# Attention ten slots behind the search, with the maxima transposed ahead of the slot's scores

**Profile.** The page is one execution under the profiler, slowest core; times in us unless marked ns, Lnnn a source line. Parts: engine busy times, 40 slices in busy tenths (PEclk is TensorE's granted clock), DMA queues, the critical chain, the costliest instruction groups (busy, mean ns, idle before and its releaser), DMA issues.

```text
span 274.6 us, 3825 instructions; the slowest of 8 cores (270.3 to 274.6 us)
## 1 busy us (share of the span) xinstructions
PE 265.8 (97%) x1325; PEld 94.8 (35%) x1327; DVE 196.3 (71%) x423; ACT 168.2 (61%) x330; POOL 55.2 (20%) x75
## 2 busy tenths in 40 slices
PE   6999999999999999999999999999999999999993
PEld 2334345433232332322332322332334232266461
DVE  3674446698988888888899898889895343446732
ACT  2274444577677786776677776676777777604610
POOL 9643302290760200120020021002033000002000
PEclk9995555999999999999999999999999999999967
DMA  6312544410245164100000010000001000000101
GB/s 134 76 57 60 144 134 125 120 56 0 74 145 155 62 160 104 42 3 2 0 2 6 0 41 4 0 0 4 5 0 41 4 0 0 0 2 0 58 29 38
DMA packets 8249, 12.96 MB, mean 47 GB/s; under 512 B 3368, under 2 KB 5288, under 8 KB 7792
## 3 DMA queue, kind: packets, MB, share of 16 engines
q1 hardware_dynamic: 8000, 12.54, 17.3%
q10 hardware_dynamic: 224, 0.11, 0.2%
HBM read 9.30 MB, written 3.19 MB: 46 GB/s over the span
## 4 chain that ended last, share of the span: by engine, by line
PE 94%; DVE 2%; DMA 1%; issue 0%; ACT 0%
PE ps L769 23%; PE ps L729 22%; PE ps L744 18%; PE ps L685 5%; PE ps L574 4%; PE ps L583 3%; PE ps L593 2%; PE ps L841 2%; PE ps L547 2%; PE ps L563 2%; PE ps L651 2%; PE ps L604 2%; PE ps L662 1%; PE ps L618 1%; DMA X<-in_x 1%; PE ps L644 1%
## 5 line engine op out<-in xcount | busy, mean ns | idle before, releaser
L1018 ACT ACTIVATE probs<-ps 128x512 f32<-128x512 f32 x256 | 132.6, 600 | 43.0 <-PE ps L729 43.0
L1314 DVE TENSOR_REDUCE hm<-ps 128x1 f32<-128x512 f32 x224 | 139.6, 682 | 22.0 <-PE ps L744 21.8
L729 PE MATMUL ps<-Qs,Ks 111*128 111x512 bf16 x256 | 94.0, 381 | 0.9 <-ACT qkf L923 0.7
L744 PE MATMUL ps<-Ks,Qs 108*128 108x512 bf16 x224 | 85.8, 388 | 0.2 <-DVE hm L1314 0.2
L769 PE MATMUL ps<-probs,V 128*32 128x512 f32 x512 | 68.2, 605 | 0.0
L729 PEld LDWEIGHTS ps<-Qs,Ks 111*128 111x128 bf16 x256 | 24.4, 98 | 68.1 <-ACT probs L1018 43.8
L744 PEld LDWEIGHTS ps<-Ks,Qs 108*128 108x128 bf16 x224 | 22.2, 99 | 28.9 <-DVE hm L1314 15.2
L1435 POOL TENSOR_TENSOR mparts<-mts,ones 16x128 bf16<-16x128 f32 x16 | 6.2, 390 | 124.8 <-ACT mts L930 124.2
L583 PE MATMUL ps<-den,on 12*128 12x512 f32 x32 | 18.7, 1025 | 0.0
L769 PEld LDWEIGHTS ps<-probs,V 128*32 128x32 f32 x512 | 10.1, 108 | 24.3 <-ACT probs L1018 23.2
L1160 DVE CUSTOM_DVE_ANT_0 probs<-ps,probs 128x512 f32<-128x512 f32 x16 | 10.7, 689 | 9.8 <-PE ps L583 9.8
(11 more groups left out here) (133 smaller groups left out, 201.2 us busy)
## 6 DMA issues: line engine op xcount, KB each, us to landing
Ks<-k_scratch SPq DMA_DIRECT2D x12, 288.0 KB
Qs<-q_scratch SPq DMA_DIRECT2D x24, 144.0 KB
k_scratch<-parts_all SPq DMA_DIRECT2D x6, 192.0 KB, 3.0
q_scratch<-parts_all SPq DMA_DIRECT2D x3, 288.0 KB, 3.1
X<-in_x SPq DMA_DIRECT2D x4, 192.0 KB, 4.8
den<-r_scratch SPq DMA_DIRECT2D x3, 256.0 KB
out<-res SPq DMA_DIRECT2D x3, 192.0 KB, 2.1
Qs<-mparts SPq DMA_DIRECT2D x24, 4.0 KB, 1.7
```

Source lines behind the costliest of these rows:

```text
L729: mm = pe.matmul(ps[:, bank, n * queries:(n + 1) * queries], Ks[0:ROWS, b, g, j, kt * P:(kt + 1) * P], Qs[0:ROWS, b, half, g, j, tile * P: ...
L744: pe.matmul(ps[:, MXB + m % ROT, :], Qs[0:PAIRS, b, half, g, h, qt * P:(qt + 1) * P], Ks[0:PAIRS, b, g, h, kh * HALF:(kh + 1) * HALF], sta ...
L1018: nc.scalar.activation(probs[:, a % 2, j, :], ps[:, SCORE_BANKS[HG * a + j], :], ACT.Exp, scale=SCALE).then_inc(exp_done, 1)
L1314: nc.vector.tensor_reduce(hm[u % 2][:, h, qt, kh:kh + 1], ps[:, MXB + n % ROT, :], AX.X, ALU.max).then_inc(max_done, 1)
```

**Old kernel.**

- time, median of 3: 277.09 us
- the profiled execution: 276.49 us; span of its slowest core 274.6 us (cores 270.3 to 274.6)
- TensorE matmul busy: 265.8 us, 97%
- VectorE busy: 196.3 us, 71%
- ScalarE busy: 168.2 us, 61%
- GpSimd busy: 55.2 us, 20%
- chain that ended last: TensorE 94%: prob_v 23%, score_t 22%, score_m 18%
- attention scores: 256, 94.0 us busy
- search scores in the slots: 224, 85.8 us busy
- max reduces in the slots: 224, 139.6 us, 682 ns each
- exponentials: 256, 132.6 us; 43.0 us idle before them, waiting for the attention scores

**Task.**

```
# x: (16, 96, 32, 32); 8 heads of 12 channels, n = 1024 tokens of an image
def _L0_conv_ref(x, w_qkv, w_proj, b_proj):
    ...
    qkv = jnp.einsum('bnc,oc->bno', xt, w_qkv)
    ...
    attn = jnp.einsum('bhnd,bhmd->bhnm', q, k) * SCALE
    attn = jax.nn.softmax(attn, axis=-1)
    out = jnp.einsum('bhnm,bhmd->bhnd', attn, v)
    ...
    out = jnp.einsum('bnc,oc->bno', out, w_proj) + b_proj
    ...
def _L1_conv_ref(x, gate_w, gate_b, w1, b1, w2, b2):
    # 4 experts, the top 2 by the gate's softmax; every expert's two layers, summed with coef
    ...
x = x + _L0_conv_ref(_gn(x), ...)      # _gn: group norm, 32 groups
x = x + _L1_conv_ref(_gn(x), ...)
```

**Modification.** The attention of a step runs 10 slots behind its search instead of 11, so there is one slot fewer in all and one step more that shares its slot with a search step. The transpose of a unit's maxima (TensorE) and its copy (ScalarE) move from behind the third score pair of the slot after the unit's search to the front of that slot, ahead of its first score. The four projections of the second image are done in slots 8 and 9 instead of 8, 9 and 10.

```diff
-LEAD = 11
+LEAD = 10
...
-SECOND = {UNIT: (0,), UNIT + 1: (1,), UNIT + 2: (2, 3)}
+SECOND = {UNIT: (0, 1), UNIT + 1: (2, 3)}
...
 # TensorE, and in the same way ScalarE
                 def do_jobs(slot):
                     for job in jobs.get(slot, ()):
-                        does[job[0]](*job[1:])
+                        if job[0] != "max":
+                            does[job[0]](*job[1:])
+
+                def do_max(slot):
+                    for job in jobs.get(slot, ()):
+                        if job[0] == "max":
+                            does[job[0]](*job[1:])
...
                 for slot in range(UNIT, SLOTS):
                     a = attended(slot)
+                    do_max(slot)
                     if a == 0:
...
                 nc.scalar.activation(tables[:, 0:1], tables[:, 0:1], ACT.Exp, scale=0.0)
                 for slot in range(UNIT, SLOTS + 1):
                     a = attended(slot)
+                    do_max(slot)
                     for j in range(HG):
```

More of the change, by code:

```diff
@@ L943, in do_jobs, with do_max @@
                     for job in jobs.get(slot, ()):
-                        if job[0] in does:
+                        if job[0] in does and job[0] != "max":
+                            does[job[0]](*job[1:])
+                def do_max(slot):
+                    for job in jobs.get(slot, ()):
+                        if job[0] == "max":
                             does[job[0]](*job[1:])
```

**Estimate beforehand.** In-order TensorE was taken to set the pace where both streams run, about 2.84 us a slot. 277.1 + 7.7 (stalls) - 1.5 (front) + 1.1 (shared slot) = 284.4, lowered to 284.0 us, range 280.5 to 286.5.

**After the run.** Change in run time: +5.0%.

The changed kernel takes 292.38 us (median of four runs) against 277.74 us before; the ratio is 1.050, with a 95% interval of 1.044 to 1.056. It is slower, as forecast, by 14.6 us and not by 6.9.

What follows compares the result with a forecast made beforehand.

Steps and rivals of the forecast that it cites:

- direction: Whole kernel: slower by over 0.5%, chance 0.88; within 0.5%, 0.05; faster by over 0.5%, 0.07.
- The stall: Front of slots 16, 24, 32, 40, 48, 56 and 64: TensorE stands for the negated maxima, 7 x 1.1 = 7.7 us.
- The claim that nearly nothing of it is caught up: Slots with the transpose in front: VectorE's earlier small waits are 0.1 us at most, so nearly all of 1.1 us stays.
- The slot that is now shared: At the end: an attention-only slot of 1.75 us goes, one more step shares a 2.84 us slot, 1.1 us back.
- No new wait for the maxima's rows: Maxima's way to the queries: over 1 us sooner, about what the shorter lead asks for, so no new wait.
- The gain at the front: Start of attention, behind the second image's projections: one slot fewer saves 1 to 2 us, taken as 1.5.
- The tail: Behind the last probs-times-V matmul: the prediction gave no term or size for it.
- The alternative that was named: Transpose finds its maxima ready, no stall, slot saved gives about 2 us: 275.0 us; faster by over 0.5%, chance 0.07.

**Why the prediction had the direction and the stall right and the size wrong.**

The main cause of the slower time is the stall of TensorE at the transpose. TensorE works in order, and at the front of the slot the transpose comes right behind the unit's last search score, which VectorE has yet to reduce (0.69 us) and negate (0.19 us). With the transposes at the front and nothing else changed, the middle of the kernel grew from 185.33 to 193.66 us, 8.3 us or 1.2 at each of seven boundaries, and the kernel took 285.9 us against 276.4. The rest of the 14.6 us came from the slot that is now shared, from the tail, which no step of the prediction looked at, and from a head that gave nothing back. (Head, middle and tail are the times before, between and behind the first attention score and the last probs-times-V matmul.)

- **The stall, predicted 7 x 1.1 = 7.7 us, measured 8.3.** Right in mechanism and near in size. It was read off the kernel before: the reduce of the last tile began 0.2 us behind the score that would follow the transpose, and reduce and negation ended 1.1 us behind it. The price per boundary is a little above the wait itself (1.01 us on TensorE in the changed trace), because the transpose's own 0.1 us and the next score's start come behind it, and because the seventh wait was 1.62 us. The claim that nearly nothing of it is caught up held: the middle grew by more than the waits.
- **The slot that is now shared, predicted 1.1 us back, measured 1.1.** The changed kernel's middle (194.8 us) is 1.1 us above that of the kernel with the transposes alone (193.7). (In that difference two small things nearly cancel: the sooner projections alone add 0.4 us to the middle, 185.8 against 185.3, and the seventh wait is 1.14 us here where it is 1.62 there.) Taking out an attention-only slot of 1.75 us while another step moves into a shared slot of 2.84 us is no gain. The price was right.
- **No new wait for the maxima's rows: right.** The changed trace has none. With the shorter lead and the transposes left behind the third pair the first score of seven units waited for them (its weight load 8.4 us in all on one core, its matmul 4.5), and the middle was 192.8 us, 2.0 us better than with the stalls and still 7.5 above before. In both places that were tried the short lead is paid for, since the maxima go through one chain of engines from the last search score to the rows. A place between them, behind the first or the second pair, was not tried.
- **The gain at the front, predicted 1.5 us, measured a loss of 1.6.** This step failed, though the gain exists: with only the projections moved into slots 8 and 9 the head was 51.4 us instead of 52.9 and the kernel 0.8% faster (274.3 us against 276.4), and with the lead shorter too the head was 50.8. Counted at full clock, lead and projections save 1.7 us between the first V projection and the first attention score (13.4 to 11.7). Two things that the prediction put at nothing took it away. The first is the transpose of slot 8, the first of the eight, which it left out of its count of seven because its maxima are ready early (41.6 us). It waits for something else: its PSUM bank, which holds the V projection until ScalarE's copy, 0.78 us, with four searches behind it, at half clock; counted at full clock it costs 0.5 us. The second is larger: the clock. The first half-clock stretch lasted 30.7 to 44.4 us on five cores of the changed kernel, and 23.9 or 27.3 before; between the first V projection and the first attention score the median core spent 19.3 us at half clock instead of 13.8, which is 2.8 us of time. The sum is 0.5 + 2.8 - 1.7 = 1.6 us. The stretch is longer where that transpose stands in front (over 27.3 us on 13 of 24 cores in three kernels, on one of 40 in the five others), and with that one transpose put back in the changed kernel the head was 50.6 us instead of 54.5. Why so short a wait goes with a longer stretch was not settled, and part of the 54.5 belongs to this one execution: the same head in the kernel with the gate's flags sooner took 52.8 us.
- **The tail, predicted unchanged, measured 3.9 us longer.** This is the term that was missing altogether, and the largest part of the miss. Without it the time would have been about 288.5 us, still above the range, which ends at 286.5; with the head's gain as predicted too it would have been inside. The prediction took the slot away and did not ask what else is tied to slot numbers. The flags of the first image's gate, 17 small VectorE operations that take 3.55 us, stay at slot 74, while the last attention slot moved from 74 to 73. They slid from beside the last attention slots into the chain that ends the kernel, between the copy of the inverted denominators and the product that needs them, and TensorE stood 2.17 us. Behind this wait the clock fell, to 1.2 GHz for 6.8 us from 257.7 us on, in the middle of a tail that is a chain. The two add up: 32.6 us, the tail of before without an early half-clock stretch, 2.2 for the wait and 3.1 for the clock make 37.9, and 37.8 was measured on core 0; the median before was higher than 32.6 only because six of its cores had some half-clock time there already. In the changed kernel the flags one slot sooner took 5.3 us off the tail (38.0 to 32.7) and brought the kernel to 287.0 us, 10.5 over before instead of 14.6; in the kernel before the flags one slot later added 4.7 us to it (34.1 to 38.8) and 1.8% to the time.

By the medians, 9.5 us of the middle (8.3 stalls and 1.1 the shared slot), 3.9 of the tail and 1.6 of the head make 15.0 us, against 14.6 measured between the medians of the times.

The alternative that was named, reduces so far ahead that no stall arises (275.0 us), is refuted by the seven waits of the transpose for the negated maxima (7.2 us on core 0). VectorE is not ahead at that point by construction: its last tile of the unit is the one issued just before.

**What to carry to other kernels.**

On an engine that works in order, a step that needs another engine's answer to what was issued last costs that engine's whole latency, once per occurrence; put as much independent work between question and answer as the answer takes (here 1.0 us, over two score pairs of 0.45 us), and if a deadline does not leave room for that, the deadline is too short. When a pipeline is made one slot shorter, list everything that is tied to a slot number rather than to the work (here a chain of small operations of the gate), since it keeps its place while the end moves past it. And change one thing at a time: of the three parts of this change one alone was a gain, the projections one slot sooner (0.8%), and the two others hid it. When a head or a tail is compared between kernels, take the half-clock time out first: in the head it was more than the whole difference here.

**What was not expected of the hardware.**

A wait of 2.17 us of TensorE in a thin stretch (2.83 us busy of 5, core 0) was followed by a half-clock stretch of 6.8 us or more on all eight cores of the kernel with the flags later and of the changed one; with the flags sooner six cores had none there and two had one of 3.4 us. It turned a loss of 2.2 us into about 5. With the transposes put back and the flags late, five cores had only 3.4 us of it at first and more later, so its length is not fixed. The transpose's stall at slot 64, 1.62 us with the gate's small matmuls behind it, was followed by a half-clock stretch of 3.4 us on five of eight cores in the kernel with the transposes alone, and cost these 1.6 us; with the lead at 10 the same stall is 1.14 us and no fall of the clock followed it on any of 24 cores. The six other stalls, 1.0 us in otherwise full slots, brought no fall of the clock in any trace here. And a busy TensorE does not have the full clock for that alone: from 20 to 45 us the profile of the kernel before shows it busy in 25.0 of 25 us on core 0, at a granted clock of 0.50, so that share does not tell the clock by itself.
